# Seven-product down projection, with part of its adding moved to ScalarE and GpSimd

## What was changed

Rounds 0 to 6 of the down projection are computed as two halves (j) of seven block products each: the hidden values and the weights are cut into 2x2 blocks, and sums of blocks (S1 to S4, T1 to T4) are multiplied. A step is one product: four token tiles with four matmuls each, in four of the eight banks, so that a round has 2 x 7 x 16 = 224 matmuls in place of 256. Some products are kept in a bank and built upon by the next step that uses the same banks. VectorE adds token tiles 0 to 2 of each step to ACC; for tile 3 ScalarE copies the bank to SBUF and GpSimd adds the copy. VectorE makes S1 to S4 (once a round) and T1 to T4 of the second half and T4 of the first; GpSimd makes T1, T2 and T3 of the first half after the third pair of the round. The down weights arrive and are cast in quarters. The scaling of ACC before the residual, 32 operations, goes from VectorE to GpSimd, spread over the last four pairs. In the pairs, the sum for M1 is made from two blocks already cast to bf16 (joined) instead of from uint8. The last round's matmuls are as before.

```diff
     return [(t, oc) for oc in range(4) for t in range(4)] + [(t, oc) for t in range(4, NQT) for oc in range(4)]
+WROUND = NROUND - 1
+P_BANKS = (6, 7, 0, 1)
+Q_BANKS = (2, 3, 4, 5)
+QUARTERS = ("c12", "c22", "c11", "c21")
+HSUMS = ("S3", "S1", "S2", "S4")
+WSUMS = ("T1", "T2", "T3", "T4")
+WSLOT = ({"c11": 0, "c21": 1, "T1": 2, "T2": 3, "c12": 4, "T3": 4, "c22": 5, "T4": 1},
+         {"c11": 0, "c21": 5, "T1": 2, "T2": 1, "c12": 3, "T3": 3, "c22": 4, "T4": 5})
+DSTEP = (("A11", "c11"), ("A12", "c21"), ("S2", "T2"), ("S3", "T3"), ("S1", "T1"), ("A22", "T4"), ("S4", "c22"))
+TARGET = ((0, 0), (0, 0), (1, 0), (1, 1), (1, 1), (1, 0), (0, 1))
+FIRST_USE = (0, 2, 3, 6)
+def down_done(r, j, s, t):
+    return 56 * r + 28 * j + 4 * s + t + 1
+def acc_added(r, j, s, t):
+    return 42 * r + 21 * j + 3 * s + t + 1
+def side_no(r, j, s):
+    return 14 * r + 7 * j + s + 1
+def quarter_cast(r, j, name):
+    return 8 * r + 4 * j + QUARTERS.index(name) + 1
+def hsum(r, name):
+    return 4 * r + HSUMS.index(name) + 1
+def wsum(r, j, name):
+    return 5 * r + (4 * j - 3 if j else -3) + WSUMS.index(name) + 1
+def first_wsum(r, name):
+    return 3 * r + WSUMS.index(name) + 1
...
+        WB = [reg(AZa, 49152 + 4096 * i, 2048, BF16) for i in range(4)]
+        WB += [wide[:, 0:1024].bitcast(BF16), wide[:, 1024:2048].bitcast(BF16)]
         slot = [wst[:, i * 1024:(i + 1) * 1024] for i in range(NSLOT)]
...
+        def hblock(name):
+            if name in SH:
+                return SH[name].rearrange("p (k s) -> p k s", k=4)
+            th, ih = {"A11": (0, 0), "A12": (0, 1), "A21": (1, 0), "S1": (1, 0), "A22": (1, 1)}[name]
+            return HB[:, ih * 4096:(ih + 1) * 4096].rearrange("p (k s) -> p k s", k=4)[:, :, th * 512:(th + 1) * 512]
+        def wblock(j, name):
+            return WB[WSLOT[j][name]]
+        def accum(t, oc):
+            return ACC[:, t * 2048 + oc * 512: t * 2048 + oc * 512 + 512]
+        def target(j, s, t):
+            th, oh = TARGET[s]
+            return accum(4 * th + t, 2 * oh + j)
...
+            def first_sums(r):
+                e.wait_ge(wd_cast, quarter_cast(r, 0, "c11"))
+                e.tensor_tensor(wblock(0, "T1"), wblock(0, "c12"), wblock(0, "c11"), OP.subtract).then_inc(tp_ok, 1)
+                e.wait_ge(tp_ok, first_wsum(r, "T1"))
+                e.tensor_tensor(wblock(0, "T2"), wblock(0, "c22"), wblock(0, "T1"), OP.subtract).then_inc(tp_ok, 1)
+                e.tensor_tensor(wblock(0, "T3"), wblock(0, "c22"), wblock(0, "c12"), OP.subtract).then_inc(tp_ok, 1)
+            def side_add(r, j, s):
+                n = side_no(r, j, s)
+                acc, tmp = target(j, s, 3), SIDE[n % 2]
+                e.wait_ge(side_cp, n)
+                if r == 0 and s in FIRST_USE:
+                    e.tensor_copy(acc, tmp).then_inc(side_ok, 1)
+                else:
+                    e.wait_ge(side_ok, side_no(r, j, s) - 1)
+                    e.tensor_tensor(acc, tmp, acc, OP.add).then_inc(side_ok, 1)
+            def scale_acc(t):
+                for oc in range(4):
+                    e.tensor_tensor(accum(t, oc), accum(t, oc), wide[:, oc * 512:(oc + 1) * 512],
+                                    OP.mult).then_inc(zm_ok, 1)
             def residual(t):
-                e.wait_ge(zm_ok, 25 + t)
+                e.wait_ge(zm_ok, 4 * t + 4)
                 e.dma_start(ACC[:, t * 2048:(t + 1) * 2048], xn_d.ap()[t],
                             accum_op=OP.add).then_inc(xr_dma[t], 16)
...
+                    if r == WROUND:
+                        e.dma_start(wide[:], bass.AP(dsc_d, 0, [[0, 128], [1, D]])).then_inc(dsc_dma, 16)
                 hidden(pr, "C21", 1, 0, U1, G1)
                 hidden(pr, "C12", 0, 1, U2, G2)
+                if r == WROUND:
+                    if pr % 4 == 0:
+                        e.wait_ge(acc_ok, 42 * WROUND)
+                        e.wait_ge(side_ok, 14 * WROUND)
+                        e.wait_ge(dsc_dma, 16)
+                    scale_acc(2 * (pr % 4))
+                    residual(2 * (pr % 4))
                 hidden(pr, "C11", 0, 0, U1, G0)
                 hidden(pr, "C22", 1, 1, U0, G3)
-                if pr >= NPAIR - 4:
-                    residual(2 * (pr - (NPAIR - 4)))
-                    residual(2 * (pr - (NPAIR - 4)) + 1)
-            for n, (t, oc) in enumerate(down_groups(NROUND - 1)):
+                if r == WROUND:
+                    scale_acc(2 * (pr % 4) + 1)
+                    residual(2 * (pr % 4) + 1)
+                elif pr % 4 == 2:
+                    first_sums(r)
+                elif pr % 4 == 3:
+                    for j in range(2):
+                        for s in range(7):
+                            side_add(r, j, s)
+            for n, (t, oc) in enumerate(last_groups()):
                 if n == 31:
                     break
...
+            def cast_quarter(r, j, name):
+                if j == 0:
+                    if r:
+                        e.wait_ge(dn_mm, 56 * r)
+                    else:
+                        e.wait_ge(op_mm, 2 * NQT)
+                        e.wait_ge(bias_ok, 2 * NQT)
+                elif name == "c12":
+                    e.wait_ge(dn_mm, down_done(r, 0, 2, 3))
+                    e.wait_ge(t_ok, wsum(r, 0, "T4"))
+                    e.wait_ge(tp_ok, first_wsum(r, "T3"))
+                elif name == "c22":
+                    e.wait_ge(dn_mm, down_done(r, 0, 3, 3))
+                elif name == "c11":
+                    e.wait_ge(dn_mm, down_done(r, 0, 0, 3))
+                else:
+                    e.wait_ge(dn_mm, down_done(r, 0, 6, 3))
+                cast_piece(quarter_cast(r, j, name) - 1, wblock(j, name))
...
+            def side_copy(r, j, s):
+                n = side_no(r, j, s)
+                e.wait_ge(dn_mm, down_done(r, j, s, 3))
+                if n >= 3:
+                    e.wait_ge(side_ok, n - 2)
+                e.activation(SIDE[n % 2], ps[(Q_BANKS if s % 2 else P_BANKS)[3]][:],
+                             AF.Identity).then_inc(side_cp, 1)
+            def side_copies(r):
+                e.wait_ge(h_ok, 16 * r + 15)
+                for j in range(2):
+                    for s in range(7):
+                        side_copy(r, j, s)
+                        if j == 0 and s == 2:
+                            cast_quarter(r, 1, "c12")
+                        elif j == 0 and s == 3:
+                            cast_quarter(r, 1, "c22")
+                        elif j == 0 and s == 5:
+                            cast_quarter(r, 1, "c11")
+                        elif j == 0 and s == 6:
+                            cast_quarter(r, 1, "c21")
             def copy_bank(pr, name, step, dst, src):
...
+                        cast_chunk(k - 1)
+                elif k == 1:
+                    cast_quarter(r, 0, "c12")
+                    cast_quarter(r, 0, "c22")
                 elif k == 2:
-                    down_cast(4 * r + 1)
+                    cast_quarter(r, 0, "c11")
+                    cast_quarter(r, 0, "c21")
                 e.wait_ge(cmb_ok, combo(pr, "Vg"))
                 silu(pr, "C21", G1, 1)
...
+            def joined(pr, w):
+                n = block_no(pr, "M1" + w)
+                e.wait_ge(blk_a, act_block(pr, "M3" + w))
+                e.wait_ge(st_mm, n - NSLOT + 1)
+                if w == "u":
+                    e.wait_ge(blk_v, dve_block(pr, "M1g"))
+                e.tensor_tensor(slot[n % NSLOT], slot[block_no(pr, "M4" + w) % NSLOT],
+                                slot[block_no(pr, "M3" + w) % NSLOT], OP.add).then_inc(blk_v, 1)
...
@@ -949,39 +1138,76 @@
                     total(pr + 1, "M5g", "g", "A11", "A12")
                     total(pr + 1, "M5u", "u", "A11", "A12")
                 if nxt:
-                    total(pr + 1, "M1g", "g", "A11", "A22")
...
+            def h_sum(r, name, out, a, b, op):
+                e.tensor_tensor(hblock(out), hblock(a), hblock(b), op).then_inc(hs_ok, 1)
+            def w_sum(r, j, name, a, b):
+                e.tensor_tensor(wblock(j, name), wblock(j, a), wblock(j, b), OP.subtract).then_inc(t_ok, 1)
+            def w_first(r, j):
+                e.wait_ge(wd_cast, quarter_cast(r, j, "c11"))
+                e.wait_ge(dn_mm, down_done(r, 0, 4, 3))
+                w_sum(r, j, "T1", "c12", "c11")
+                e.wait_ge(t_ok, wsum(r, j, "T1"))
+                e.wait_ge(dn_mm, down_done(r, 0, 5, 3))
+                w_sum(r, j, "T2", "c22", "T1")
+                w_sum(r, j, "T3", "c22", "c12")
+            def w_fourth(r, j):
+                e.wait_ge(wd_cast, quarter_cast(r, j, "c21"))
+                e.wait_ge(dn_mm, down_done(r, j, 1, 3))
+                if j:
+                    e.wait_ge(t_ok, wsum(r, j, "T2"))
+                else:
+                    e.wait_ge(tp_ok, first_wsum(r, "T2"))
+                w_sum(r, j, "T4", "c21", "T2")
+            def add(r, j, s, ts=(0, 1, 2)):
+                for t in ts:
```

(152 more changed lines are left out.)

66 lines of the change are left out of this document (35 added, 31 removed).

## What the kernel has to compute

```python
x = layernorm(x + attention(x, w_qkv, b_qkv, w_out, b_out))
g = x @ Wg.T            # W = (w - 128) * scale[:, None]
u = x @ Wu.T
h = silu(g) * u         # 8192 wide
x = layernorm(x + h @ Wd.T)
```

## Where the time went without the edit

| what | value |
|---|---|
| TensorE (PE) busy | 2035.8 us, 97% of the span |
| VectorE (DVE) busy | 1315.1 us, 63% |
| ScalarE (ACT) busy | 814.6 us, 39% |
| GpSimd (POOL) busy | 335.3 us, 16% |
| chain that ended last | PE 91%, of it the pairs (L1244) 36%, the down projection (L1308) 21% |
| weight sum of two uint8 blocks on DVE, 128x1024 (L819) | x192, mean 1674 ns |
| ScalarE copy of a PSUM bank, 128x512 float32 (L614) | x128, mean 587 ns |
| ScalarE cast of down weights, 128x2048 (L608) | x64, mean 1994 ns |
| granted TensorE clock, all cores | 0.995 to 0.998 of full |

### Its profile

How to read it: one execution, slowest core, us unless ns; L and a number is a source line. 1 busy time by engine, 2 the same in 40 slices (tenths; PEclk the granted TensorE clock), 3 DMA queues, 4 the chain that set the end, 5 groups by cost and what they waited for, 6 DMA issues and landing times.

```text
span 2094.7 us, 33733 instructions; the slowest of 8 cores (2086.2 to 2094.7 us)
## 1 busy us (share of the span) xinstructions
PE 2035.8 (97%) x11484; PEld 1065.3 (51%) x11484; DVE 1315.1 (63%) x2177; ACT 814.6 (39%) x1043; POOL 335.3 (16%) x268
## 2 busy tenths in 40 slices
PE   5999999999999899999999999999999999999998
PEld 3566666666666544444444444444444444444443
DVE  0344455445545747895685685784784884877758
ACT  0233333333333612263253353352451551541544
POOL 2000000000000134131121121120120220220336
PEclk9999999999999999999999999999999999999999
DMA  9969467455564774211011020110110110110455
GB/s 150 123 91 108 83 102 113 78 98 94 89 102 86 112 181 190 85 61 35 27 61 41 23 79 21 51 51 21 51 51 21 51 51 21 51 51 21 104 125 185
DMA packets 174037, 164.18 MB, mean 78 GB/s; under 512 B 139184, under 2 KB 147376, under 8 KB 168752
## 3 DMA queue, kind: packets, MB, share of 16 engines
q1 hardware_dynamic: 152864, 102.25, 20.3%
q0 software_dynamic: 21008, 59.77, 16.8%
HBM read 153.48 MB, written 16.78 MB: 81 GB/s over the span
## 4 chain that ended last, share of the span: by engine, by line
PE 91%; DMA 4%; DVE 2%; issue 1%; ACT 1%; POOL 1%; POOLq 0%; DVEq 0%; another core or an unknown queue 0%; ACTq 0%; SPq 0%
PE ps L1244 36%; PE ps L1308 21%; PE ps L1041 9%; PE ps L1067 9%; PE ps L1232 5%; PE ps L1055 5%; PE ps L1118 3%; PE ps L1084 3%; DMA AXa<-xkv 2%; DMA XS<-XS 1%; DMA AWa<-AWa 1%; DMA stgu<-wg 0%; POOL AXa L403 0%; PE ps L1217 0%; PE ps L1157 0%
## 5 line engine op out<-in xcount | busy, mean ns | idle before, releaser
L1244 PE MATMUL ps<-AZa,wst 128*128 128x512 bf16 x3072 | 670.4, 380 | 3.4 <-DVE wst L827 3.1
L1244 PEld LDWEIGHTS ps<-AZa,wst 128*128 128x128 bf16 x3072 | 300.7, 98 | 367.7 <-issue 7.3
L1308 PE MATMUL ps<-AZa,AWa 128*128 128x512 bf16 x2048 | 443.3, 379 | 0.0
L480 POOL TENSOR_TENSOR AWa<-AWa 128x512 bf16<-128x512 f32 x128 | 201.2, 1582 | 959.3 <-ACT AWa L626 959.3
L819 DVE SCALAR_TENSOR_TENSOR wst<-stgu 128x1024 bf16<-128x1024 uint8 x192 | 317.2, 1674 | 20.8 <-DMA stgu<-wg 8.9
L1308 PEld LDWEIGHTS ps<-AZa,AWa 128*128 128x128 bf16 x2048 | 200.4, 98 | 241.6
L721 DVE TENSOR_SCALAR_CACHE_REDUCE AWa<-ps 128x512 f32<-128x512 f32 x192 | 125.0, 689 | 184.8 <-PE ps L1084 183.0
L963 DVE TENSOR_TENSOR AXa<-ps,AXa 128x512 f32<-128x512 f32 x192 | 130.7, 690 | 172.1 <-PE ps L1308 171.8
L1067 PE MATMUL ps<-wst,AXa 128*128 128x256 bf16 x1792 | 206.4, 274 | 0.0
L1067 PEld LDWEIGHTS ps<-wst,AXa 128*128 128x128 bf16 x1792 | 176.2, 98 | 26.8
L608 ACT ACTIVATE AZa<-stgd,c 128x2048 bf16<-128x2048 uint8 x64 | 124.5, 1994 | 153.6 <-PE ps L1308 143.0
(11 more groups left out here) (111 smaller groups left out, 1727.3 us busy)
## 6 DMA issues: line engine op xcount, KB each, us to landing
stgu<-wg SPq DMA_DIRECT2D x32, 512.0 KB, 3.5
stgu<-wu SPq DMA_DIRECT2D x32, 512.0 KB, 4.4
stgd<-wd SPq DMA_DIRECT2D x32, 512.0 KB, 5.1
wst<-wqk POOLq DMA_DIRECT2D x16, 512.0 KB, 7.8
AXa<-xkv POOLq DMA_DIRECT2D x16, 512.0 KB, 39.8
wst<-wv POOLq DMA_DIRECT2D x8, 1024.0 KB, 8.4
stgu<-wqk POOLq DMA_DIRECT2D x16, 512.0 KB, 7.6
AXa<-wout POOLq DMA_DIRECT2D x16, 512.0 KB, 9.6
```

Of the source, the lines that this page charges most:

```text
L480: e.tensor_tensor(HB[:, k * 1024 + th * 512: k * 1024 + th * 512 + 512], up, gate, OP.mult).then_inc(h_ok, 1)
L1244: r = e.matmul(out, slot[n % NSLOT][:, dc * 128:(dc + 1) * 128], x[:, dc * 512:(dc + 1) * 512], start=(first and dc == 0), stop=(dc == 7), ...
L1308: m = e.matmul(ps[DOWN_BANKS[n % 8]][:], HB[:, kk * 1024 + t * 128: kk * 1024 + t * 128 + 128], wd[:, kk * 512:(kk + 1) * 512], start=(kk ...
```

## A guess before measuring

TensorE, busy 97% of the span, was taken to bound the kernel. 2094.6 us, minus 48.5 us for fewer matmuls, plus 8 us of stall, gave 2054 us, range 2046 to 2067.

## Measured

Change in run time: +2.1%.

The kernel became slower: 2141.28 us median (2131.02 to 2454.41, 10 runs) against 2094.86 us for the kernel before; the ratio is 1.0206 with a 95% interval of 1.0177 to 1.0235, which leaves disturbed runs out. The profiled execution took 2133.16 us, and its slowest core spans 2131.6 us.

What follows compares the result with a forecast made beforehand.

Steps and rivals of the forecast that it cites:

- The saving: Rounds 0 to 6 of the down projection: 224 instead of 256 matmuls each, 48.5 us less if nothing else stalls TensorE.
- VectorE needs 40 us in a round of 48.5 us: Changed rounds: 42 adds of 0.69 us plus nine bf16 sums estimated at 1.2 us each fit on VectorE.
- 1 to 1.5 us of stall a round: Start of each of seven rounds: S1 and S2 ready after 6.4 us, S2 needed after 6.9; 8 us in all.
- a queue ahead of a hidden product: Fourth pair: GpSimd's three weight sums take 15 to 19 us, so the first hidden product slips 2 to 6 us.
- The scaling fits beside GpSimd's products in the last round: Last round: GpSimd's scaling was said to fit beside its products; no time was added to the sum for it.
- The way to the other side: In a round, VectorE's sums grow to 3.36 us, VectorE needs 10 us more than TensorE: about 2120 us; slower chance 0.03.

## Afterwards

### Why the prediction was wrong

It forecast 2054 us, 2046 to 2067, with within 2% the likeliest; the kernel took 2141.28 us, 2.06% more than before by ratio.

The main cause of the slowdown is that GpSimd was given SBUF work beside VectorE's sums, and that the two keep each other out for whole instructions. With the three weight sums of each round moved from GpSimd to VectorE, and nothing else, the kernel took 2070.5 us (ratio 0.9882): a change of about 3.2% of the time, all of the loss and more. A round with its four pairs went from 157.0 to 146.7 us, where its matmuls alone give 145.1.

- **The saving, 48.5 us from 7 x 32 matmuls of 0.216 us: right.** With the sums on VectorE, GpSimd's adds started after S2, and its scaling cut to 16 columns, the kernel took 2049.1 us, where the forecast without any stall was 2046. That the two are so close is in part chance: a wait of 0.7 us was left in each round, 5 us in all, and the last four pairs took 4.9 us less than in the kernel before (96.7 against 101.6), which the prediction did not count on.
- **VectorE needs 40 us in a round of 48.5 us, so it fits: right.** Its 42 adds and nine sums kept it busy for 41.8 us of the last such round but one, and for 45.4 us together with the pair's work that ran into the round. Its adds took 0.68 us as forecast and a sum of 2048 columns 1.2 us alone, but 1.6 to 2.0 us on average in the groups made beside GpSimd's adds. From the fourth step on TensorE did not wait for it.
- **1 to 1.5 us of stall a round, 8 us in all: this step failed.** The loss was 12 us in the last of these rounds, 4.9 us in the fourth pair and 7 us at the start of the round, and 11 us on average over six of them. The prediction counted GpSimd's three weight sums only as a queue ahead of a hidden product. That queue did not form: GpSimd ended the sums 18.4 us into the pair, close to the 17 us at which the first hidden product was due, but the inputs of that product were there only 24.9 us into it, as VectorE was late. What the sums did, and the prediction had at nothing, was to hold up three of VectorE's differences of weight blocks, 1.2 us of work each, to 4.9, 4.5 and 4.5 us, and TensorE waited 3.0 us in the fourth pair for what VectorE did between them. The late pair then made the last hidden product 1.9 us later (6.7 us into the round, 4.8 us with the sums on VectorE), and GpSimd's first two adds stretched S1 and S2 from 2.5 to 4.3 us.
- **Idle time was priced at its length.** After idle times of 3.0 and 3.7 us TensorE ran at a granted clock of 0.50, that is 1.2 GHz, for 3.2 and 3.8 us, so that the 3.0 us cost the pair 4.9. With waits of 1.8 and 1.9 us, in the kernels with the sums on VectorE or with GpSimd's adds held back until S2 was made, the 16 matmuls behind them took 3.61 us, at full clock. The Trainium skill, "TensorE: Matmul & The Clock Gate", Part 1, names these two levels, 1.2 and 2.4 GHz; the windows agree, 0.50 and 1.00.
- **The scaling fits beside GpSimd's products in the last round: wrong.** The last four pairs took 109.5 us, 7.9 us more than before. Cutting the scaling from 512 to 16 columns, in the kernel that already had the sums on VectorE and GpSimd's adds later, took 14 us off (2063.2 to 2049.1 us), and the last four pairs fell from 107.8 to 96.7 us. The trace shows two ways, which no run separates: VectorE's differences shut out by the multiplications (one took 5.65 us), and hidden products queued behind them.
- **The way to the other side, GpSimd's reads slowing VectorE's sums, was near the mechanism, in the wrong place.** It let VectorE's sums inside a round grow to 3.36 us, so that VectorE would bound the whole round, for 2120 us; the prediction gave a kernel slower by over 2% a chance of 0.03. The sums grew to 1.6 to 2.0 us on average, and inside a round TensorE waited almost only ahead of the second and third steps. Of the 12 us lost in a round, 10.3 went with the three weight sums that GpSimd made in the pair ahead of it.

The Trainium skill states the rule in "SBUF — State Buffer", section "Who interferes with whom": a VectorE instruction with two SBUF inputs contends with a GpSimd instruction that reads SBUF, and what the two contend for is "an exclusive lock". The traces agree: a difference of two SBUF blocks ended 1.1 us after GpSimd's sum of 4.5 us, a combination with a PSUM input took 0.67 us beside one, and splitting GpSimd's sums into pieces of 512 columns took the pair's stall away. Those pieces still ended late enough to hold up the hidden products behind them, so the kernel took 2099.0 us: the queue is a second, smaller cost of long work on GpSimd, about 3.6 us a round in that kernel.

The trace of before had the sign: VectorE's sum of two uint8 blocks averaged 1.67 us and ran in 1.21 us where GpSimd was idle, and GpSimd's hidden products averaged 1.58 us against 1.27 us. One such sum, in the timeline before, ended 1.1 us after the hidden product that it had met, and the next, with GpSimd idle, took 1.21 us:

```profile
1871.66 1.27 POOL L480 TENSOR_TENSOR AWa<-AWa 128x512 bf16<-128x512 f32 x1 [2.70 <-ACT AWa L626]
...
1872.10 1.91 DVE L819 SCALAR_TENSOR_TENSOR wst<-stgu 128x1024 bf16<-128x1024 uint8 x1
...
1874.53 1.21 DVE L819 SCALAR_TENSOR_TENSOR wst<-stgu 128x1024 bf16<-128x1024 uint8 x1
```

What stays open: why the last four pairs of the kernel before took 101.6 us and not 96.7, since both the sum for M1 and the order of the residual transfers had changed too; what the new sum for M1 brings by itself; and when VectorE gets in between short instructions of GpSimd and when it does not.

### What to carry to other kernels

GpSimd's idle share is not free time when VectorE works from SBUF: price every GpSimd instruction as time in which VectorE's two-SBUF-input instructions stop, look at what VectorE has to deliver in that window, and place such instructions where VectorE works from PSUM. The three sums took GpSimd 14 us of a round; moved to VectorE they took 3.7 us. And price a gap in TensorE at the rate of the matmuls behind it, not at its length alone.

### What the runs showed of the hardware that was not expected

- The two engines exclude each other for an instruction's length, as above, in both directions: GpSimd's product of 1.27 us took 2.33 us beside VectorE's sum of 1.21 us.
- Against four float32 multiplications of GpSimd back to back VectorE twice waited for all four (5.65 us beside 5.20 us). In another of the last pairs it got in between them (differences of 1.7 to 2.3 us, and the four took 7.9 us), and so it did between the 512-column pieces of the weight sums. No run here shows what decides it, so short instructions on GpSimd are not always a cure.
- GpSimd took 4.5 to 5.0 us for a bf16 sum of 2048 columns, VectorE 1.2 us.
- Removing part of a stall gave more than its share: starting GpSimd's adds later took 1.8 us of idle time off a round and 4.1 us off its length, since the slow matmuls went with it.
